# A chunked first attention, a bias load behind a barrier, causal scores begun early, and a subtraction moved from VectorE to Pool

**Profile.** How to read it: one execution, slowest core, us unless ns; L and a number is a source line. 1 busy time by engine, 2 the same in 40 slices (tenths; PEclk the granted TensorE clock), 3 DMA queues, 4 the chain that set the end, 5 groups by cost and what they waited for, 6 DMA issues and landing times.

```text
span 735.6 us, 15560 instructions
## 1 busy us (share of the span) xinstructions
PE 606.7 (82%) x5383; PEld 409.7 (56%) x5383; DVE 513.3 (70%) x1206; ACT 382.2 (52%) x808; POOL 201.6 (27%) x334
## 2 busy tenths in 40 slices
PE   3889899999976499385799999787899999844992
PEld 2566346655564499263366666443455665533992
DVE  8378778888556166785888878468588888461674
ACT  1557077777731164066266656553477777501651
POOL 4302800000004545004143433309200000026452
PEclk8999699999985699597999999987899999967897
DMA  3173764432021111207743241018733430021104
GB/s 91 2 258 101 168 160 105 90 67 67 3 57 29 37 34 38 65 2 176 186 122 74 66 94 41 3 29 199 196 67 90 99 76 2 1 69 46 35 33 134
DMA packets 55085, 59.07 MB, mean 80 GB/s; under 512 B 10416, under 2 KB 47184, under 8 KB 51984
## 3 DMA queue, kind: packets, MB, share of 16 engines
q1 hardware_dynamic: 51648, 52.56, 29.1%
q0 software_dynamic: 2496, 5.12, 2.2%
q10 hardware_dynamic: 864, 0.39, 0.2%
HBM read 38.92 MB, written 18.74 MB: 78 GB/s over the span
## 4 chain that ended last, share of the span: by engine, by line
PE 63%; DVE 13%; DMA 8%; ACT 5%; issue 4%; another core or an unknown queue 4%; SPq 1%; POOL 1%; ACTq 0%; DVEq 0%; POOLq 0%
PE bank L508 12%; PE bank L464 10%; PE bank L480 9%; PE bank L986 6%; PE bank L997 5%; DMA QS<-MT 5%; PE bank L524 3%; PE bank L316 3%; DVE MN L653 2%; DVE HAT L272 2%; DMA KS<-k_parts 2%; PE bank L537 1%; ACT PR L597 1%; PE bank L322 1%
## 5 line engine op out<-in xcount | busy, mean ns | idle before, releaser
L653 DVE TENSOR_REDUCE MN<-bank 128x2 f32<-128x512 f32 x384 | 250.4, 688 | 66.9 <-PE bank L464 42.3
L597 ACT ACTIVATE PR<-bank 128x512 f32<-128x512 f32 (+1 forms) x384 | 207.9, 563 | 123.3 <-PE bank L480 121.5
L464 PE MATMUL bank<-KS,QS 126*128 126x256 bf16 (+1 forms) x768 | 153.6, 273 | 12.4 <-DVE MN L653 7.4
L480 PE MATMUL bank<-QS,KS 128*128 128x256 bf16 (+1 forms) x768 | 139.7, 264 | 9.6 <-DMA QS<-MT 5.3
L508 PE MATMUL bank<-PR,VP 128*32 128x256 f32 (+1 forms) x1536 | 115.3, 373 | 1.8 <-POOL PR L738 1.3
L464 PEld LDWEIGHTS bank<-KS,QS 126*128 126x128 bf16 x768 | 66.9, 103 | 62.6 <-DVE MN L653 38.0
L746 POOL COPY VP<-V 128x64 f32<-128x64 f32 x96 | 22.3, 237 | 256.6 <-PE bank L508 256.6
L480 PEld LDWEIGHTS bank<-QS,KS 128*128 128x128 bf16 x768 | 64.6, 98 | 31.8 <-ACT PR L597 15.0
L997 PE MATMUL bank<-W,PR 128*128 x368 | 54.4, 288 | 11.1 <-issue 9.4
L986 PE MATMUL bank<-PR 128*128 128x128 f32 x368 | 54.8, 293 | 9.4 <-issue 5.0
L1184 POOL DMA_INDIRECT moe_out<-PR,IDS x46 | 45.6, 990 | 49.7 <-DVE PR L1160 49.1
(11 more groups left out here) (236 smaller groups left out, 887.0 us busy)
## 6 DMA issues: line engine op xcount, KB each, us to landing
QS<-q_parts SPq DMA_DIRECT2D x63, 192.0 KB
KS<-k_parts SPq DMA_DIRECT2D x63, 192.0 KB
q_parts<-QP SPq DMA_DIRECT2D x24, 192.0 KB, 5.5
k_parts<-KP SPq DMA_DIRECT2D x9, 384.0 KB, 5.1
q_parts<-QP SPq DMA_DIRECT2D x24, 128.0 KB, 5.1
W<-in_w SPq DMA_DIRECT2D x1, 2048.0 KB, 13.1
hat_rows<-HAT SPq DMA_DIRECT2D x8, 256.0 KB, 3.0
XT<-moe_out SPq DMA_DIRECT2D x8, 256.0 KB, 3.6
```

The costliest lines, as they stand in the source:

```text
L464: last = pe.matmul(d, QS[0:SHIFT, bass.ds(slot_of(b) + n * S + qt * P, P)], KS[0:SHIFT, bass.ds(slot_of(b) + n * S, w)], start=True, stop= ...
L480: last = pe.matmul(d, KS[:, bass.ds(slot_of(b) + n * S + kt * P, P)], QS[:, bass.ds(slot_of(b) + n * S + lo, S - lo)], start=True, stop=True)
L597: act.activation(PR[:, (n % 8) * CH:(n % 8) * CH + w], bank[2 + n % 2][:, 0:w], ACT.Exp, scale=HEAD_SCALE).then_inc(s["exped"], 1)
L653: dve.tensor_reduce(out=o, in_=bank[n % 2][:, :].rearrange("p (t k) -> p t k", k=S), axis=AX_X, op=ALU.max, negate=True).then_inc(s["maxed ...
```

**Old kernel.**

| what | value |
|---|---|
| three runs | 736.1, 737.23, 739.04 us (median 737.23) |
| the profiled execution | 737.33 us, span 735.6 us |
| busy in the span | PE 606.7 us (82%), DVE 513.3 (70%), ACT 382.2 (52%), POOL 201.6 (27%) |
| chain of waits, by engine | PE 63%, DVE 13%, DMA 8%, ACT 5%, issue 4%, another core or an unknown queue 4% |
| 0 to 53.0 us, first attention | PE 36.8 us busy, DVE 34.4, ACT 22.3, POOL 14.6; clock 0.94 |
| 53.0 to 301.5, ffn | PE 211.8, DVE 172.4, ACT 131.8, POOL 66.3; clock 0.88 |
| 301.5 to 481.0, causal | PE 149.0, DVE 135.8, ACT 96.4, POOL 54.5; clock 0.94 |
| 481.0 to 735.6, ffn | PE 209.0, DVE 170.8, ACT 131.7, POOL 66.1; clock 0.88 |

**Reference program.**

```
def _L0_attn_a_ref(x, Qw, Kw, Vw):                 # x is the layer-normalized input
    Q, K, V = x @ Qw, x @ Kw, x @ Vw
    scores = jnp.einsum('bqd,bkd->bqk', Q, K) / jnp.sqrt(d) + mask       # causal
    return jnp.einsum('bqk,bkd->bqd', jax.nn.softmax(scores, axis=-1), V)

def _L0_attn_b_ref(x, ...):                        # 16 heads of 8 features
    q_c_norm = _rms_norm(xh @ W_DQ.T @ W_UQ.T, q_norm_w);  q = [q_c_norm, q_c_norm @ W_QR.T]
    k_c, v_c = split(xh @ W_DKV.T @ W_UKV.T);  k = [_rms_norm(k_c, k_norm_w), xh @ W_KR.T]
    attn = softmax(q k^T * scale + causal);  out = (attn @ v_c) @ W_O.T

x = x + _L0_attn_a_ref(_layernorm(x), ...)
x = x + _L0_ffn_ref(_layernorm(x), ...)
x = x + _L0_attn_b_ref(_layernorm(x), ...)
x = x + _L0_ffn_ref(_layernorm(x), ...)
```

**Patch.** In the first attention X comes in two transfers (4 and 12 tiles), and the clearing of QS and VP moves from VectorE to Pool, behind the ones of KS. The first chunk is normalized, turned and projected alone; the other chunks are turned and projected inside the attention steps, one piece (turn, Q and K, V) behind each of three of four steps. Pool makes the hats of tiles 8 to 15. The scale of the scores goes into the copy of Q, and the maximum is negated by its own instruction, so the scalar operation (L430) falls away. VectorE instead of ScalarE copies V. Turned chunks and V share one bank, products have one bank instead of two.

SP issues B2R after the barrier instead of before it. The 32 warm matmuls of the first ffn layer become 12 of 512 columns.

In the causal layer the transposes of chunks 2 and 3 come after the first group's projections; the last two groups' transposes move into the core, behind the second and third head of batch 0; VectorE's key sum and query rest of the last chunk come after batch 0's fifth maximum. The core starts when all groups are scaled, without warm matmuls, and batch 1 instead of batch 0 waits for all third parts. Pool makes the keys' rest (`k_rest`), before each chunk's third parts; `r2` counts queries' rests only.

```diff
+            def turn(c):
+                pe.wait_ge(s["hat"], 4 * c + 4)
+                at_least(pe, s["v_ev"], c)
+                for i in range(4):
+                    last = pe.transpose(bank[5][:, i * P:(i + 1) * P], hat_(4 * c + i), IDF[:, :])
+                last.then_inc(s["xt_ps"], 1)
+            def project_qk(c):
...
+                at_least(pe, s["q_ev"], c)
+                at_least(pe, s["k_ev"], c)
+                xc = XT[:, c * CH:(c + 1) * CH]
+                pe.matmul(bank[6][:, :], wa["Qw"][:, :], xc, start=True, stop=True).then_inc(s["q_ps"], 1)
+                pe.matmul(bank[7][:, :], wa["Kw"][:, :], xc, start=True, stop=True).then_inc(s["k_ps"], 1)
...
+            warm(pe, WARM)
+            turn(0)
+            project_qk(0)
+            project_v(0)
             for step_ in range(NT + 2):
...
+                    if t % 4 == 0:
+                        pe.wait_ge(s["q_ev"], t // 4 + 1)
+                        pe.wait_ge(s["k_ev"], t // 4 + 1)
...
-                    at_least(pe, s["done"], t - 1)
+                    at_least(pe, s["done"], t)
...
+                c = step_ // 4 + 1
+                if c < NC:
+                    if step_ % 4 == 0:
+                        turn(c)
+                    if step_ % 4 == 1:
+                        project_qk(c)
+                    if step_ % 4 == 2:
+                        project_v(c)
+                if step_ == NT - 2:
+                    pe.wait_ge(ld["b1"], 16)
+                    pe.transpose(bank[6][:, 0:E * FC], B1R, IDF[0:E * FC, 0:E * FC]).then_inc(s["b1_ps"], 1)
...
-            ln_act(act, s)
-            transpose_act(act, s)
...
+            act.activation(TABLE[:, :], EPS[:, 0:1], ACT.Sqrt)
+            deviation(act, s, 0, 4, 1)
+            x_turned(0)
+            deviation(act, s, 4, NT, 2)
+            queries(0)
             act.activation(TABLE[:, :], EPS[:, 0:1], ACT.Exp)
...
+                c = t // 4 + 1
+                if c < NC and t % 4 == 1:
+                    x_turned(c)
+                if c < NC and t % 4 == 2:
+                    queries(c)
...
+            act.wait_ge(s["b1_ps"], 1)
+            act.activation(B1C[:, :], bank[6][:, 0:E * FC], ACT.Copy)
...
+            def keys(c):
+                dve.wait_ge(s["k_ps"], c + 1)
+                dve.tensor_copy(KT[:, c * CH:(c + 1) * CH], bank[7][:, :]).then_inc(s["k_ev"], 1)
+            def values(c):
+                dve.wait_ge(s["v_ps"], c + 1)
+                dve.tensor_copy(V[:, c * CH:(c + 1) * CH], bank[5][:, :]).then_inc(s["v_ev"], 1)
             dve.wait_ge(ld["x"], 16)
-            ln_dve(dve, s, X)
...
+            ln_variance(dve, s, X, 0, 0, 4)
+            ln_scale(dve, s, 0, 4, 1)
+            ln_hat(dve, s, X, False, 0, 4)
+            dve.wait_ge(ld["x_rest"], 16)
+            ln_variance(dve, s, X, 4, 4, NT)
+            ln_scale(dve, s, 4, NT, 2)
+            keys(0)
+            ln_hat(dve, s, X, False, 4, 8)
+            values(0)
             for step_ in range(NT + 2):
+                c = step_ // 4 + 1
+                if c < NC and step_ % 4 == 2:
+                    keys(c)
+                if c < NC and step_ % 4 == 3:
+                    values(c)
...
-                    dve_then(dve, dve.tensor_reduce(out=tok["a"][:, t:t + 1], in_=bank[t % 2][:, 0:w], axis=AX_X,
-                                                    op=ALU.max))
-                    dve.tensor_scalar(tok["nm"][:, t:t + 1], tok["a"][:, t:t + 1], -(float(P) ** -0.5), None,
-                                      ALU.mult).then_inc(s["maxed"], 1)
+                    dve.tensor_reduce(out=tok["nm"][:, t:t + 1], in_=bank[t % 2][:, 0:w], axis=AX_X, op=ALU.max,
+                                      negate=True).then_inc(s["maxed"], 1)
...
+                    if causal and b == 0 and n in (1, 2):
+                        b_pre_turn(pe, s_pre, GROUPS - 3 + n)
...
             if causal:
-                pe.wait_ge(s_pre["v_ev"], NC)
-                pe.wait_ge(s_pre["r2"], 2 * NC)
+                pe.wait_ge(s_pre["scaled"], GROUPS)
+                pe.wait_ge(s_pre["v_ev"], NC - 1)
+                for i in range(2):
+                    pe.matmul(bank[i][:, P:S], IDB[:, :], MSK[:, P:2 * P], start=True, stop=True)
             else:
                 pe.wait_ge(s_pre["v_ev"], 2)
-            warm(pe, WARM, 0)
-            if causal:
-                for i in range(2):
-                    pe.matmul(bank[i][:, P:S], IDB[:, :], MSK[:, P:2 * P], start=True, stop=True)
-            pe.wait_ge(s_pre["q_done"], 2 * NC if causal else 2)
+                warm(pe, WARM, 0)
+                pe.wait_ge(s_pre["q_done"], 2)
             batch(0, True, False, False)
-            if not causal:
-                pe.wait_ge(s_pre["v_ev"], NC)
-                pe.wait_ge(s_pre["q_done"], 2 * NC)
+            pe.wait_ge(s_pre["v_ev"], NC)
+            pe.wait_ge(s_pre["q_done"], 2 * NC)
             batch(1, True, True, False)
             for b in range(2, B):
...
+                    if causal and b == 0 and n == 4:
+                        keys_sum(dve, s_pre, NC - 1)
...
-                warm(pe, 2 * WARM)
+                for _ in range(DENSE):
+                    pe.matmul(bank[7][:, :], IDB[64:P, :], KS[64:P, 0:CH], start=True, stop=True)
...
-            transpose_pe(pe, s)
-            for step_ in range(GROUPS + 3):
...
+            warm(pe, WARM)
+            x_turned(0)
+            x_turned(1)
+            for step_ in range(GROUPS + 1):
...
                 if g < GROUPS:
-                    pe.wait_ge(s["xt"], 2 if c == 0 else NC)
+                    pe.wait_ge(s["xt"], c + 1)
                     at_least(pe, s["scaled"], g - 2)
...
-                g = step_ - 3
-                c = g // 2
...
+                if g == 0:
+                    x_turned(2)
+                    x_turned(3)
+                if g >= 3:
+                    b_pre_turn(pe, s, g - 3)
+        def b_pre_turn(pe, s, g):
+            c = g // 2
+            pe.wait_ge(s["scaled"], g + 1)
+            if g == 0:
+                pe.wait_ge(s["xt"], NC)
+            if g % 2 == 0:
+                at_least(pe, s["r2"], c)
+                at_least(pe, s["kw"], c)
...
+            last.then_inc(s["turned"], 1)
+            if g % 2 == 0:
+                at_least(pe, s["kk"], c)
+                pe.matmul(bank[6][:, :], BDG[:, :], XT[:, c * CH:(c + 1) * CH], start=True, stop=True)\
+                    .then_inc(s["g_ps"], 1)
...
                 if g < GROUPS:
                     act.wait_ge(s["qk_ps"], g + 1)
                     at_least(act, s["ms"], g - 1)
                     act.activation(SQ[g % 2], bank[QKB[g % 3]][:, :], ACT.Square).then_inc(s["sq"], 1)
+                if g == 0:
+                    x_turned(2)
+                    x_turned(3)
...
+                    keys_sum(dve, s, c)
+        def keys_sum(dve, s, c):
+            dve.wait_ge(s["g_ps"], c + 1)
+            at_least(dve, s["qa"], 2 * c)
+            at_least(dve, s["k_rest"], c)
+            dve.wait_ge(s["kw"], c + 1)
+            dve.tensor_tensor(KK, bank[6][:, :], KW, ALU.add).then_inc(s["kk"], 1)
+            dve.wait_ge(s["qa"], 2 * c + 1)
+            at_least(dve, s["q_done"], 2 * c - 3)
+            dve.scalar_tensor_tensor(out=rest(c, 0), in0=halves(bank[4][:, :]), scalar=QNW,
...
+        def b_pre_pool(pool, s):
+            for c in range(NC):
+                pool.wait_ge(s["qa"], 2 * c + 2)
+                at_least(pool, s["q_done"], 2 * c - 2)
+                pool.tensor_tensor(rest(c, 1), halves(KK), part(KP, c, 0), ALU.subtract).then_inc(s["k_rest"], 1)
+                for i, buf in enumerate((QP, KP)):
+                    pool.wait_ge(s["ka"], 2 * c + i + 1)
+                    pool.tensor_tensor(part(buf, c, 2), rest(c, i), part(buf, c, 1),
+                                       ALU.subtract).then_inc(s["q_done"], 1)
...
-            sp.dma_start(X[:, :].rearrange("p (t c) -> p t c", c=P),
-                         bass.AP(a["x"].tensor, 0, [[P, P], [P * P, NT], [1, P]])).then_inc(ld["x"], 16)
+            for sem, t, n in ((ld["x"], 0, 4), (ld["x_rest"], 4, NT - 4)):
+                sp.dma_start(tile_(X, t, n).rearrange("p (t c) -> p t c", c=P),
+                             bass.AP(a["x"].tensor, t * P * P, [[P, P], [P * P, n], [1, P]])).then_inc(sem, 16)
...
-            repeated(B2R[:, :], "b2", E * P, ld["moe"])
             sp.wait_ge(ld["ffn"], 144)
             sp.wait_ge(ld["small"], 36 * 16)
...
             phase_end(sp, ph["sp"], k)
+            repeated(B2R[:, :], "b2", E * P, ld["moe"])
...
+            pool.wait_ge(pa["hat"], 8)
+            ln_hat(pool, pa, X, False, 8, NT)
             pool.wait_ge(pa["hat"], NT)
             done(pool.memset(KS[64:P, :].bitcast(I32), ONES16))
+            done(pool.memset(QS[64:P, :].bitcast(I32), 0))
+            done(pool.memset(VP[:, :], 0.0))
...
-            dve.memset(QS[64:P, :].bitcast(I32), 0)
```

(73 more changed lines are left out.)

72 lines of the change are left out of this document (22 added, 50 removed).

**Predicted.** PE has 63% of the span in the chain of waits, so edits on other engines pay only where PE waits. 737.33 - 8.3 (first attention) - 4.2 (causal layer) = 724.8 us, range 719 to 731.5.

**Effect.** Run time went down by 1.5%.

The changed kernel took 727.27 us (median of four executions, 726.99 to 728.62), the kernel before beside it 738.13. The ratio is 0.985, with a 95% interval of 0.981 to 0.990. The forecast was 724.8, 2.5 us too low; the result lies inside its range of 719.0 to 731.5.

The account below looks back on a forecast made before the run.

Parts of the forecast that it names:

- First attention: First stage, up to the barrier: earlier start and chunks filling PE's gaps end it at 44.7 against 53.0, 8.3 us less.
- Rival (3), Pool's port: Pool's memsets and hats lock out VectorE, first stage ends 5.1 us late, program slower at 742.8; chance 0.10.
- Bias load: SP's B2R issue, moved behind the barrier, is over by 51 and costs 0, at most 5 us.
- The matmuls behind the barrier: Next layer's 12 warm matmuls, hidden by its normalization: cost 0, at most 2.1 us later at the lower clock.
- The causal layer: Scores start 9 us earlier, the shift only 4 to 5; gain 4.2 us, bounds 0 and 7.
- rival (1): Causal layer gives nothing: late load, or key sum amid maxima and exp table eat the early start; 729.0, chance 0.17.
- At full clock this is 2 us earlier: Causal layer: with PE at full instead of half clock, the shift's issue comes 2 us before the forecast 352.3.
- The sum: Whole program: 737.33 less 8.3 for the first attention and 4.2 for the causal layer, 724.8 us.

Follow-up runs that it names:

- e8: The changed kernel with the load of B2R back ahead of the barrier; 737.87 us profiled, a single execution.
- e7: The changed kernel, half-row matmuls kept, with 4 and 8 warm matmuls in the two waits that end the first attention; ratio to before 0.985.
- e3: The changed kernel with 32 full-row warm matmuls of 256 columns ahead of the causal scores; ratio to before 0.986.
- e4: The kernel before with only the causal layer's part of the change; ratio to before 0.993 (0.989 to 0.997), 738.04 us profiled.
- e10: e6 without SyncE's wait for the second shift, so only matmuls are added to the changed kernel; ratio to before 0.983.
- e11: The changed kernel once more, unedited, for a second profile; ratio to before 0.983, 725.37 us profiled.
- e2: The changed kernel with its 12 half-row matmuls of 512 columns behind the barrier as 24 of 256 columns, still 64 rows; ratio to before 0.984.
- e6: Changed kernel with full-row matmuls behind the barrier, warm ones in drain, before causal scores and in batch 0, batch 2's loads held for second shift; ratio 0.983.
- e9: e6 with SyncE's wait for the second shift moved behind batch 2's loads; ratio to before 0.978.

**Why the prediction was right or wrong.**

**First attention: right.** 8.3 forecast, 9.1 in the first pair of profiles, with the landmarks in place: first turn 9.0 (9.09), first scores 13.5 (13.77), 7.7 per four steps (7.5 and 7.2), end 44.7 (barrier 44.16). X's first tiles were there at 3.8 instead of 4.9, but the first turn ran at the pace of half clock, 1.06 instead of 0.53, and the two nearly cancel. Pool's hats took 0.78 us each instead of 0.58, and its clearing ended at 33.0 instead of 31, as hidden as I had it.

**Rival (3), Pool's port: fell.** VectorE's maxima took 0.27 to 0.29 and 0.41 to 0.43 us beside Pool's memsets, and the same after them, as the one at 35.36:

```profile
23.65 0.43 DVE L483 TENSOR_REDUCE t_nm<-bank 128x1 f32<-128x256 f32 x1 [0.30 <-PE bank L379]
35.36 0.41 DVE L483 TENSOR_REDUCE t_nm<-bank 128x1 f32<-128x256 f32 x1
```

By the Trainium skill ("SBUF — State Buffer", Who interferes with whom) they had nothing to contend for; the trace agrees. One of my readings against this rival was wrong: the copy of the earlier trace rows starts at 23.55, in the last 0.07 us of the memset that ends at 23.62, and not in its middle. The copy before it lies inside and took 0.69 too, so the argument stands:

```profile
20.94 0.69 DVE L422 COPY U<-bank 128x512 f32<-128x512 f32 x1 [2.65 <-PE bank L352]
```

**Bias load: right.** Over at 49.28, "over by 51" forecast; e8 shows the cap.

**The matmuls behind the barrier: the step that failed.** "In the shadow of its normalization: 0", at most 2.1 at the lower clock. Measured: 3.4 us at the store, 4.2 at the sixteenth shift. I had bounded those 12 matmuls at 4.95 us, their exact length, but not that everything behind them would also run at half clock until 54.8: two chunks' transposes in 1.97 us, then the first chunk's Q and K in 2.08 and 1.91, where the next chunk's took 1.02 each. The cause stands one step earlier, in the drain that I costed only in time. In its last two steps PE waits 0.56 us for the exponential and 0.60 us for VectorE to empty the one bank of the products (before, its last two gaps were 0.29 and 0.25):

```profile
42.68 0.68 PE L397 MATMUL bank<-V,PR 128*128 128x128 f32 x4 [0.60 <-DVE X L489]
```

e7 fills this wait and the one at the barrier, and the loss is gone. That a second bank would do the same is not shown.

**The causal layer: start right, price wrong in the profiles.** Scores were forecast 42.2 us behind the layer's first transfer and came at 42.5; the shift at 54.5, and it came at 55.4, with the hole behind the fifth maximum that I had drawn. The half clock there was foreseen. The failed step is the one sentence "behind that PE is nearly full until the layer ends, so what counts is when that transfer is issued". The first shift was issued 3.2 us earlier, the second still 3.3. But its transfer took 5.80 instead of 4.72, and batch 1 began at a clock of 0.72 where before it had 1.00 (the changed kernel, then the kernel before):

```profile
362.03:368.03 6.00, 5.83 (x59) 0.72 0.51 150
```

```profile
366.78:372.78 6.00, 5.01 (x68) 1.00 0.83 245
```

1.4 was left at the third shift, 0.8 at the fourth and to the end. The 16 warm matmuls that the change removes may have paid for some of that clock, and I had booked them as a saving. It is not shown that they did: with 32 put back (e3) the clock was 1.00 in the first two of the steps shown above and 0.51 in the third. In these profiles the outcome of rival (1), a layer that gives nothing, came true, though by the clock and the queue and not by its causes. Since e4's whole programs allow 2 to 8 us, it is not shown that this holds in most executions. "At full clock this is 2 us earlier" also held: e10's shift came at 52.64 instead of 54.5. (My walk gives 356.41 - 352.3 = 4.1, not 4.2; the slip changes nothing.)

**The sum.** By the touched stages it is 737.3 - 9.1 + 4.2 - 0.8 = 731.6, just outside my range; the stretches that the diff leaves alone gave 3.2 and brought the profile near its 728.6. Over these profiles such a stretch varies by itself: the one between the first feed-forward layer's sixteenth shift and the causal layer's first transfer took 102.3 to 105.5 us. That the total lies within 2.5 us of the forecast is in part luck.

**What to carry to other kernels.**

Matmuls that do no work may be holding the clock for what follows: before removing or thinning them, look at the granted clock of the next 20 us, and cost a lower clock there, not only their own time. An earlier start counts only as far as the next late thing allows: follow the second transfer and the second batch too. And where a kernel crosses such clock changes, one profile of each version can't settle a term of a few us; take the same stage from several, and set it beside the times of whole programs.

**What the hardware showed that I had not expected.**

While matmuls over 64 of 128 rows ran with PE full, the clock stayed at 1.2 GHz in four profiles (0.50 in changed, e11, e2, e8); in one profile with 24 full-row ones 2.4 GHz came back about 3 us after they began. As PE also stood at 1.2 GHz for 5 us of nearly full work over 126 and 128 rows, this may be the rows or may be chance. The half rows didn't make it fall either (e7: 1.00 throughout).

Where the clock changes is not fixed by the program: behind the barrier the same kernel was back at 1.00 at about 54.8 in one execution and at about 51.6 in the other (e11). At the program's very start the first Q took 1.13 us in the changed kernel, but in e10, whose code is the same there, twice as much:

```profile
10.79 2.07 PE L357 MATMUL bank<-XT,a_Qw 128*128 128x512 f32 x2 [0.69 <-ACT XT L420]
12.66 1.88 PE L358 MATMUL bank<-XT,a_Kw 128*128 128x512 f32 x2
```

Q and K together are 1.8 us later there, which is most of the 2.2 us by which e10's first barrier is later than the second profile's of the changed kernel (46.29 against 44.12). The clock column has 1.00 at the start of every profile, so that these matmuls ran at the lower level is read from their times: 16 warm matmuls took 3.59 us there, and 24 took 2.78 at 1.00 behind the barrier of e6. The Trainium skill ("TensorE: Matmul & The Clock Gate", The HAM clock gate) says that the number of slow matmuls at a start differs from run to run of the same kernel; these rows, of two kernels with the same code there, agree.

A transfer of 8 KB, the second shift, cost 1.90 us alone (e6) and 7.87 amid loads that SP had just issued (e9).
